# Interleaving nodes and features over the two partition blocks of a two-layer graph network

## The diff under test

Node n lies on partition n // 2 in block n % 2, and the same holds for features and weight rows, where before it lay on partition n % 128 in block n // 128. A partition's two rows of x, of the output and of a weight are then 2 KB in a row in memory, and the two blocks of a transposed operand are fed by one tile row of 64 elements, 256 bytes. Products take every second column of the stationary operand. VectorE's transposes read every second element of the tile rows; TensorE's transposes read their source and write PSUM in steps of two; ScalarE writes z in steps of two. The number of instructions on the engines and of transfers is unchanged.

```diff
--- before.py
+++ after.py
@@ -24,11 +24,12 @@
     SWITCH = STEADY + 2
     BY_DMA = SWITCH + 2
 
-    x_rows = x_in.rearrange("g (b p) d -> g p b d", p=P)
-    out_rows = out.rearrange("g (b p) d -> g p b d", p=P)
-
-    x_tiles = x_in.rearrange("g (q a) (d c b) -> g c a d q b", a=TILE, b=TILE, c=P // TILE)
-    adj_tiles = adj_in.rearrange("g (q a) (d c b) -> g c a d q b", a=TILE, b=TILE, c=P // TILE)
+
+    x_rows = x_in.rearrange("g (p b) d -> g p b d", p=P)
+    out_rows = out.rearrange("g (p b) d -> g p b d", p=P)
+
+    x_tiles = x_in.rearrange("g (q a) (c f) -> g c a q f", a=TILE, c=P // TILE)
+    adj_tiles = adj_in.rearrange("g (q a) (c f) -> g c a q f", a=TILE, c=P // TILE)
 
 
 
@@ -62,8 +63,8 @@
             return ctx.enter_context(nc.semaphore(name))
 
         x = sb("x", [P, 2, NB, D])
-        xs = sb("xs", [P, 2, DB, N // TILE, TILE])
-        adjs = sb("adjs", [P, 2, NB, N // TILE, TILE])
+        xs = sb("xs", [P, 2, N // TILE, TILE * DB])
+        adjs = sb("adjs", [P, 2, N // TILE, TILE * NB])
         xt = sb("xt", [P, 3, DB, N])
         at = sb("at", [P, 4, NB, N])
         xt_hi, xt_lo = sb("xt_hi", [P, 3, DB, N], f32r), sb("xt_lo", [P, 3, DB, N], f32r)
@@ -215,7 +216,7 @@
                 load_x_tiles(k + 6)
 
             def load_wk(i):
-                sp.dma_start(wk[:, i], wk_in[i].rearrange("(b p) d -> p b d", p=P)).then_inc(s_wk[i], 16)
+                sp.dma_start(wk[:, i], wk_in[i].rearrange("(p k) d -> p k d", k=DB)).then_inc(s_wk[i], 16)
 
             load_x(0)
             load_wk(2)
@@ -225,7 +226,7 @@
             load_adj_tiles(0)
             load_x_tiles(2)
             load_adj_tiles(1)
-            sp.dma_start(wcat[:], w1_in.rearrange("(b p) f -> p b f", p=P)).then_inc(s_wcat, 16)
+            sp.dma_start(wcat[:], w1_in.rearrange("(p k) f -> p k f", p=P)).then_inc(s_wcat, 16)
             load_x_tiles(3)
             load_adj_tiles(2)
             load_x_tiles(4)
@@ -396,7 +397,7 @@
                 nc.scalar.activation(dst, src, ACT.Copy).then_inc(finished, 1)
 
             act.dma_start(aw_row[:], aw_in.rearrange("d one -> one d")).then_inc(s_aw, 16)
-            act.dma_start(wv[:], wv_in.rearrange("(b p) d -> p b d", p=P)).then_inc(s_wv, 16)
+            act.dma_start(wv[:], wv_in.rearrange("(p k) d -> p k d", k=DB)).then_inc(s_wv, 16)
             act.dma_start(bv_row[:], bv_in.rearrange("(one d) -> one d", one=1)).then_inc(s_bv, 16)
             act.dma_start(ab[:], ab_in.rearrange("(one d) -> one d", one=1).broadcast_to([P, 1])).then_inc(s_ab, 16)
             act.dma_start(bk_row[:], bk_in.rearrange("(one k) d -> one k d", one=1)).then_inc(s_bk, 16)
@@ -416,7 +417,7 @@
                         act.wait_ge(s_si_in[c % 2], si_landed(c))
                         si = si_all[:, c % 2].rearrange("p q b -> p b q")
                     for jb in range(NB):
-                        nc.scalar.activation(z[:, jb].rearrange("p (b q) -> p b q", q=P), si, ACT.Prelu,
+                        nc.scalar.activation(z[:, jb].rearrange("p (q b) -> p b q", q=P), si, ACT.Prelu,
                                              bias=scores[:, c % 2, SJ, jb:jb + 1], alpha=SLOPE).then_inc(a_z, 1)
                     act.wait_ge(a_z, done_block(c, NB - 1))
                     if c >= BY_DMA:
@@ -753,16 +754,16 @@
                     if here(c - 3 - NATURAL):
                         dve.wait_ge(g_xt, done_tiled(c - 3))
                     dve.wait_ge(s_xs[c % 2], landed(c - NATURAL, TRANSFERS))
-                    nc.vector.transpose(xt[:, c % 3].rearrange("p d n -> p (d n)"),
-                                        xs[:, c % 2].rearrange("p d q b -> p (d q b)")).then_inc(v_xt, 1)
+                    nc.vector.transpose(xt[:, c % 3].rearrange("p k (q a) -> p q k a", a=TILE),
+                                        xs[:, c % 2].rearrange("p q (b k) -> p q k b", k=DB)).then_inc(v_xt, 1)
 
             def transpose_adj(c):
                 if here(c):
                     if here(c - 4):
                         dve.wait_ge(g_at, done(c - 4))
                     dve.wait_ge(s_adj[c % 2], landed(c, TRANSFERS))
-                    nc.vector.transpose(at[:, c % 4].rearrange("p d n -> p (d n)"),
-                                        adjs[:, c % 2].rearrange("p d q b -> p (d q b)")).then_inc(v_at, 1)
+                    nc.vector.transpose(at[:, c % 4].rearrange("p k (q a) -> p q k a", a=TILE),
+                                        adjs[:, c % 2].rearrange("p q (b k) -> p q k b", k=NB)).then_inc(v_at, 1)
 
             def low_g(c, b):
                 if here(c):
@@ -947,7 +948,7 @@
             def product(dst, left, right, b, depth=range(2), first=True):
                 left_hi, left_lo = left
                 right_hi, right_lo = right
-                rows = slice(b * P, (b + 1) * P)
+                rows = slice(b, None, NB)
                 for lh, rh in ((left_hi, right_lo), (left_lo, right_hi), (left_hi, right_hi)):
                     for kb in depth:
                         last = nc.tensor.matmul(dst, lh[:, kb, rows], rh[:, kb], start=first, stop=True,
@@ -956,10 +957,10 @@
                 return last
 
             def transposed(dst, src):
-                for c in range(2):
+                for k in range(2):
                     for r in range(2):
-                        last = nc.tensor.transpose(dst[:, c, r * P:(r + 1) * P], src[:, r, c * P:(c + 1) * P],
-                                                   ident[:])
+                        last = nc.tensor.transpose(dst[:, k].rearrange("p (n r) -> p r n", r=2)[:, r],
+                                                   src[:, r].rearrange("p (f k) -> p k f", k=2)[:, k], ident[:])
                 return last
 
             def keep_clock(times):
```

## What the kernel has to compute

```python
def _L0_gnn_ref(X, A, Wv, bv, aw, ab, Wk, bk):
    Xw = X @ Wv + bv
    sj, si = Xw @ aw[:d, 0], Xw @ aw[d:, 0]
    e = leaky_relu(sj[:, None, :] + si[:, :, None] + ab[0], negative_slope=0.2)
    alpha = A * jnp.exp(e)
    transition = alpha / (jnp.sum(alpha, axis=-1, keepdims=True) + 1e-12)
    H, Xk = 0, X
    for k in range(3):
        H = H + Xk @ Wk[k] + bk[k]
        Xk = einsum('bij,bjd->bid', transition, Xk)
    return relu(H)

def _L1_gnn_ref(x, adj, W):
    agg = einsum('bij,bjf->bif', adj, x) / maximum(sum(adj, -1), 1e-6)
    return relu(einsum('bnf,of->bno', concatenate([x, agg], 2), W))

x = layernorm(x + _L0_gnn_ref(x, adj, ...))
x = layernorm(x + _L1_gnn_ref(x, adj, W))
```

## Where the time went without the edit

| | before |
|---|---|
| device time, median of 3 (lowest to highest) | 408.72 us (408.59 to 409.07) |
| profiled execution: its time, its span | 410.48 us, 408.7 us |
| TensorE matmul busy | 395.1 us, 97% |
| TensorE weight load busy | 352.5 us, 86% |
| VectorE busy | 334.8 us, 82% |
| ScalarE busy | 270.1 us, 66% |
| GpSimd busy | 307.0 us, 75% |
| DMA packets (of these under 512 B) | 157120 (136211) |
| granted TensorE clock, mean | 0.997 of full speed |
| share of TensorE in the chain that ended last | 83% |

### Profiler output for the unedited kernel

How to read it: one execution, slowest core, us unless ns; L and a number is a source line. 1 busy time by engine, 2 the same in 40 slices (tenths; PEclk the granted TensorE clock), 3 DMA queues, 4 the chain that set the end, 5 groups by cost and what they waited for, 6 DMA issues and landing times.

```text
span 408.7 us, 8113 instructions
## 1 busy us (share of the span) xinstructions
PE 395.1 (97%) x2491; PEld 352.5 (86%) x2491; DVE 334.8 (82%) x895; ACT 270.1 (66%) x555; POOL 307.0 (75%) x490
## 2 busy tenths in 40 slices
PE   7999999999999999999999999999999999999983
PEld 4888999888899999889989988999998889888772
DVE  3588888689888888888888889888888888887886
ACT  3657678476777667677766677776667677766541
POOL 1146687788888888888888888888888888876463
PEclk9999999999999999999999999999999999999998
DMA  7755455155545545545345455445445634321002
GB/s 187 140 90 107 79 114 112 33 113 115 92 92 94 113 91 106 116 87 121 82 104 94 104 111 113 91 94 115 77 106 107 116 68 92 63 56 37 26 27 77
DMA packets 157120, 38.44 MB, mean 94 GB/s; under 512 B 136211, under 2 KB 156820, under 8 KB 157078
## 3 DMA queue, kind: packets, MB, share of 16 engines
q1 hardware_dynamic: 156656, 37.67, 45.5%
q10 hardware_dynamic: 422, 0.27, 0.2%
HBM read 29.50 MB, written 8.41 MB: 93 GB/s over the span
## 4 chain that ended last, share of the span: by engine, by line
PE 83%; issue 4%; POOL 3%; POOLq 3%; ACT 3%; DVE 2%; DMA 1%; ACTq 0%
PE vh_ps L953 30%; PE go_ps L953 29%; PE u_ps L953 11%; PE e_ps L953 10%; PE ta_ps L961 4%; POOLq L279 1%; DMA wv<-in_L_gnn_Wv 1%; POOLq L277 1%; POOL xw L320 1%; POOL res L336 1%; ACT x L491 1%; ACT xw L429 0%; ACT z L419 0%; DVE score_scratch L624 0%; DVE et L722 0%
## 5 line engine op out<-in xcount | busy, mean ns | idle before, releaser
L468 ACT ACTIVATE xwx<-go_ps 128x256 f32<-128x256 f32 x60 | 23.1, 384 | 50.3 <-PE go_ps L953 50.1
L271 POOL TENSOR_TENSOR v_lo<-v,v_hi 128x512 fp32r<-128x512 f32 x30 | 39.0, 1301 | 18.3 <-ACT v_hi L396 18.2
L278 POOL TENSOR_TENSOR ln_rstd<-ln_var,minus_half 128x2 f32<-128x2 f32 x63 | 44.4, 704 | 9.0
L645 DVE BATCH_NORM_STATS2 bn<-y 128x6 f32<-128x256 f32 x126 | 47.1, 416 | 1.0
L320 POOL TENSOR_TENSOR xw<-xw,bias 128x512 f32<-128x512 f32 x32 | 41.8, 1305 | 3.7 <-ACT xw L429 3.7
L953 PE MATMUL vh_ps<-w_lo,xt_hi 128*128 128x512 f32 x128 | 43.4, 420 | 0.3 <-DVE v L801 0.3
L271 POOL TENSOR_TENSOR xt_lo<-xt,xt_hi 128x512 fp32r<-128x512 f32 x30 | 38.9, 1299 | 4.9 <-ACT xt_hi L396 4.9
L617 DVE TENSOR_TENSOR u_lo<-u_ps,u_hi 128x512 fp32r<-128x512 f32 x32 | 22.0, 687 | 24.9 <-ACT u_hi L396 24.9
L271 POOL TENSOR_TENSOR at_lo<-at,at_hi 128x512 fp32r<-128x512 f32 x31 | 40.2, 1297 | 1.8 <-ACT at_hi L396 1.8
L953 PE MATMUL vh_ps<-w_hi,xt_lo 128*128 128x512 f32 x128 | 40.2, 395 | 0.0
L953 PE MATMUL vh_ps<-w_hi,xt_hi 128*128 128x512 f32 x128 | 40.2, 394 | 0.0
(11 more groups left out here) (159 smaller groups left out, 1214.9 us busy)
## 6 DMA issues: line engine op xcount, KB each, us to landing
x<-in_x SPq DMA_DIRECT2D x32, 256.0 KB, 2.8
adjs<-in_adj SPq DMA_DIRECT2D x128, 64.0 KB, 3.2
result<-res SPq DMA_DIRECT2D x31, 256.0 KB, 3.8
xs<-in_x SPq DMA_DIRECT2D x120, 64.0 KB, 2.9
si_all<-si_rows SPq DMA_DIRECT2D x25, 128.0 KB, 4.0
wk<-in_L_gnn_Wk SPq DMA_DIRECT2D x3, 256.0 KB, 5.2
wcat<-in_L_gnn_W SPq DMA_DIRECT2D x1, 512.0 KB, 4.5
si_rows<-scores SPq DMA_DIRECT2D x25, 1.0 KB, 3.8
```

Source lines behind the costliest of these rows:

```text
L271: nc.gpsimd.tensor_tensor(dst, src, hi.bitcast(f32), ALU.subtract).then_inc(finished, 1)
L278: nc.gpsimd.tensor_tensor(ln_rstd[:, layer], ln_var[:, layer], minus_half[:], ALU.pow)
L468: nc.scalar.activation(xwx[:, c % 2, b], go_bank(c)[:, b, D:2 * D], ACT.Copy)
L645: nc.vector.bn_stats(bn[:, b], y[:, b])
```

## Measured

| | before | after |
|---|---|---|
| device time, median of 6 (lowest to highest) | 408.80 us (408.52 to 409.07) | 412.45 us (411.86 to 412.59) |
| profiled execution: its time, its span | 410.48 us, 408.7 us | 411.86 us, 410.1 us |
| TensorE matmul busy | 395.1 us | 397.7 us |
| TensorE weight load busy | 352.5 us | 361.4 us |
| VectorE, ScalarE, GpSimd busy | 334.8, 270.1, 307.0 us | 335.7, 271.3, 306.3 us |

What follows compares the result with a forecast made beforehand. The prediction took TensorE to bound the kernel and strided operands and PSUM writes to be free: 408.72 us minus 0.5 to 1 us at the start gave about 408.1 us, range 406.8 to 415.0.

Steps and rivals of the forecast that it cites:

- the upper part of the range: Range up to 415.0 us; four strided transposes taking twice as long gave about 419 us, half that penalty 414.
- That TensorE's pace bounds the steady stretch, and that halving the number of DMA pieces buys nothing there: From 200 to 360 us: TensorE busy all 160.00 us, 11.79 us per graph (a turn), DMA 0.48 busy; no gain.
- That the strided VectorE transposes and ScalarE stores stay hidden: VectorE's transposes (0.70 us) and ScalarE's z stores (0.515 us) step by two; even 0.1 us more on each stays hidden.
- That the stationary operands step for free: TensorE's products: stationary operands stepping by 8 bytes cost nothing, as fp32 may step by up to four.
- That a strided write to PSUM would be the way to a slower kernel, at 0.35 us a turn: TensorE's four transposes take twice as long in each of 32 turns, about 419 us; loss of any size, chance 0.3.
- That weight loads might double and push the time past 450 us: TensorE's weight loads double from 190 ns, 48 short products a turn cannot hide them, past 450 us; chance 0.1.
- That the start gains 0.5 to 1 us: First 20 us: larger DMA pieces remove a tenth to a fifth of the 5.25 us wait for wv, 0.5 to 1 us.

## Looking back

### Why the prediction was wrong

The main cause is that TensorE's stationary operands do not step by two for free: their weight loads take longer, and TensorE, which sets the pace of the kernel, starts its matmuls less often. With stationary operands in steps of two elements (8 bytes) as the only change, the kernel before took 412.62 us, ratio 1.0084 (1.0063 to 1.0105), against 1.0087 (1.0074 to 1.0100) for the whole change; with all of TensorE's accesses contiguous the changed kernel took 409.13 us, ratio 1.0005 (0.9996 to 1.0015). The time of 412.45 us lies inside the forecast range of 406.8 to 415.0 us, but a gain was forecast and a loss came; the upper part of the range stood for a strided write to PSUM, which turned out to cost next to nothing, so that the range holds the time is luck.

- **That TensorE's pace bounds the steady stretch, and that halving the number of DMA pieces buys nothing there:** right. TensorE is busy 160.00 of 160 us in both, and the DMA share fell from 0.48 to 0.41 without effect.
- **That the strided VectorE transposes and ScalarE stores stay hidden:** right. They went from 699 to 701 ns and from 515 to 524 ns.
- **That the stationary operands step for free:** the step that failed. The sum held zero for it. Weight loads of the products grew from 188 to 197 ns at the median, those of the transposes from 140 to 209 ns. In one turn of 11.80 us the products' phases grew by 0.074 us and the four transposes by 0.053, together 0.127. From the eight transposes of W1 (`go_ps<-ident,wcat`) near 20 us to the last aggregation near 400 us that made 3.47 us (379.79 against 383.26), and the timed runs lost 3.65. With the step taken out of the products alone, the changed kernel spent 381.18 us in that stretch and took 410.29 us in all; with it taken out of the transposes' source alone, 381.73 us and 411.62 us. So of the 3.47 us some 2.1 belong to the products and 1.5 to the transposes. The argument was that the Trainium skill (SBUF — State Buffer, Door 1: The DMA port swizzle, its note on 16-byte cachelines) lets fp32 stride up to four elements for free. For weight loads the runs disagree with it: the measurement decides. For VectorE's reads, which went from 699 to 701 ns at a step of two, the trace agrees. A row of before could have warned: weight loads were busy 145 of 160 us, so there may be little to hide a longer one behind.
- **That a strided write to PSUM would be the way to a slower kernel, at 0.35 us a turn:** the transposes did get longer, but by 0.053 us and not for that reason. With the writes contiguous and the source strided they stayed at 0.406 us, and the kernel took 413.12 us; with the source contiguous and the writes strided they were back at 0.355, against 0.353 before. The same note says that any non-contiguous access to PSUM significantly slows matmuls; for these 128-column transposes the runs do not bear it out, and no run here tries it for wider outputs.
- **That weight loads might double and push the time past 450 us:** the right operand, far too large a price. The load of a product grew by 9 ns, not by 190, and that of a transpose by 69 ns.
- **That the start gains 0.5 to 1 us:** not borne out. The kernel with all of TensorE contiguous and the large pieces took the time of before, ratio 1.0005 (0.9996 to 1.0015), which leaves no room for 0.5 us. wv landed 3.6 to 4.8 us after its issue with 2 KB pieces and 4.4 to 5.3 us with 1 KB, so mostly sooner, but this did not carry through: TensorE reached the transposes of W1 at 18.4 to 20.4 us with 2 KB pieces and at 18.7 to 20.5 us with 1 KB. The start varied by up to 2 us between traces with pieces of the same size. What makes it vary was not settled.

Not explained in full either: why the loss differs so among products, 0.022 and 0.026 us a turn for u and the second vh (the matmuls into u_ps, and the second group into vh_ps), 0.006 for e and 0.011 for the aggregation, of nearly equal columns. For e a part of it shows in the traces: the medians of its loads grew by 3 to 6 ns, those of u, the second vh and the aggregation by 6 to 9. Why the aggregation lost less than u with loads that grew alike stays open.

### What to carry to other kernels

Where TensorE starts matmuls back to back, the layout of the stationary operand is part of its pace: keep its columns next to each other, and put a permutation into the DMA or an engine with idle time, as VectorE here, whose transposes took 701 instead of 699 ns. What a step in the moving operand would cost, no run here shows. In share of its phase the step of two cost most where a matmul has fewest columns to hide a longer load behind: 15% of the 128-column transposes, 0.5 to 1.8% of the phases of 256 or 258 columns, 0.1 to 0.2% of those of 512. The transposes also load another type, fp32 instead of fp32r, so columns are not the only difference there. To tell a loss in the steady stretch from the chance of the start, measure between two instructions that every trace has: here that gave the same length within 0.04 us for three traces, where their spans differed by 1.9 us. Halving the number of DMA packets was worth nothing in a stretch where TensorE waits for no DMA: with TensorE's accesses contiguous, the stretch from 20 to 400 us took 379.81 us with the larger pieces and 379.79 with the smaller.

### What the runs showed of the hardware

- Weight load of 128 columns: fp32 in a transpose 140 ns contiguous, 209 ns at a step of two; fp32r in a product 187 to 192 and 194 to 199 ns (medians). The step's price was hidden in part behind the matmuls: four loads longer by 69 ns each lengthened a group of four transposes by 53 ns, and twelve longer by some 9 ns a phase of the second vh by 26 ns.
- Four 128 x 128 fp32 transposes took 0.353 us with contiguous source and 0.355 us with PSUM written in steps of two; 0.406 us with a strided source, either way of writing.
- VectorE's 128 x 512 fp32 tile transpose reads a step of two at the same speed, 699 and 701 ns.
- 84929 instead of 157120 packets for the same 38.44 MB lowered the share of the main queue only from 45.5 to 39.1%.
